# Copying the weighted sums first and issuing the maxima's transfer behind the second exponential, in a fused attention and expert kernel

## The chip, the cores and the metric

The kernel runs as one program on one core of a Trainium2 chip. The metric is device time in microseconds of one execution; lower is better.

## The reference

```python
def reference(...):                       # x, ctx: 16 sequences x 128 tokens x 128
    # cross-attention, H = 16 heads of HD = 8
    q = layernorm(x);  Q = q @ Wq.T + bq;  K = ctx @ Wk.T + bk;  V = ctx @ Wv.T + bv
    scores = einsum('bhqd,bhkd->bhqk', Q, K) / sqrt(HD)
    attn = softmax(scores, axis=-1)
    x = x + tanh(g_xattn) * (einsum('bhqk,bhkd->bhqd', attn, V) @ Wo.T + bo)
    # 8 experts, 128 -> 512 -> 128, top 2 of the gate softmax
    f = layernorm(x);  s = softmax(f @ gate_w + gate_b);  wf = s where in the top 2, else 0
    out = 0
    for i in range(8):
        y = relu(f * wf[i] @ w1[i] + b1[i]) @ w2[i] + b2[i]
        out = where(wf[i] > 0, y, out)
    return x + tanh(g_ffn) * out
```

The last expert chosen for a token overwrites the others, so one expert per token is enough.

## The kernel before

All inputs are float32. The program is written by hand for each engine, with semaphores between them; each engine works through its own list in the order in which the code stands.

The work has three parts. A **front** (to about 25 us, and again inside the loop) normalises x, projects queries, keys and values in four chunks of four sequences, and stores bf16 parts of queries and keys into two stacks, `qst` and `kst` (tile names `q_stack`, `k_stack`), by transfers that the sync engine issues. An **attention loop** of `STEPS` = 21 steps treats 16 sequences, one per step, in a pipeline over steps. A **second part** (second layer norm, gate, scatter of rows by expert, 23 tiles of expert matmuls, scattered output) follows, and its first pieces (`CHOOSE`, `WEIGH`, `PLACE`) lie in the loop's later steps.

In step n the loop handles five sequences at different stages, which `items(n)` gives as q, m, s, v, h:

- q = n: TensorE computes scores in two halves (`scores`, line 1032), VectorE takes the maximum of each row and head pair (`maxima`, line 694), GpSimd splits it into two bf16 numbers (`split_max`, lines 404 and 405).
- m = n - 1: TensorE turns the maxima into rows (line 1080), **ScalarE copies them out of PSUM (line 546) and issues an 8 KB transfer that writes them into the query stack (line 549)**.
- s = n - 3: TensorE computes the shifted scores, keys by queries, with the stored maxima as further rows of the product (`shifted_scores`, line 1044; the wait for the stored rows is ahead of half 0), and ScalarE takes the exponential of each half (line 535).
- v = n - 4: TensorE multiplies the exponentials with the values (line 1075), ScalarE copies these weighted sums (line 567, `oT`), TensorE turns them (line 1108), VectorE divides by the sums (lines 826 and 829).
- h = n - 5: TensorE turns the weighted heads (line 1083), ScalarE copies them (line 570, `headsT`), TensorE projects them (line 1112), VectorE adds x (line 834).

The turned maxima, the weighted sums and the turned heads share one PSUM bank (`act_bank`). So ScalarE waits for all three matmul results of the step ahead of its first copy, and TensorE waits for all three copies ahead of the next step's weighted sums (lines 1066 to 1068). The scores and shifted scores share three pairs of banks in turn: the first half of scores of a step takes the pair that the second exponential of the step before has read, the second half of scores the pair of the step's first exponential.

In each step TensorE's order is: shifted scores half 0, scores half 0, weighted sums, turned maxima, turned heads, shifted scores half 1, scores half 1, front work, turned weighted sums, projection, gate products. VectorE's order is: maxima half 0, gate work, moments, maxima half 1, evacuations of the front (`take_rest`, line 649), then a wait for TensorE's turned sums, projection and gate products of this step, and then the weighted heads, the sum with x, the gate products (line 658). ScalarE's is in the diff; behind the second exponential come `high` and `turn_out` in steps 2 and 6 (`FRONT_K`: the high part of the projected keys, line 490) and `high` and `values` in steps 3 and 7 (`FRONT_Q`). Step 4 and step 8 have the gate products of the chunk (`FRONT_G`).

From step 16 on there are no scores, and both exponentials stand ahead of the copies. Maxima are copied in steps 1 to 16, weighted sums in steps 4 to 19, heads in steps 5 to 20. A copied maximum waits for the transfer of two steps before (two buffers `nmaxT`).

Of the kernel before, what the change touches and what calls it, by code (L numbers as in the profile page):

```python
# [47 lines left out]
def build(nc, io):  # L48
# [7 lines left out]
    with ExitStack() as ctx:  # L56
# [3 lines left out]
        def sem(name):  # L60
            return ctx.enter_context(nc.semaphore(name))

        packs = {n: sb(f"{n}_pack", [P, sum(w for _, w in fields)], dt)
                 for n, fields, dt in (("first", FIRST_PACK, fp32), ("value", VALUE_PACK, fp32), ("late", LATE_PACK, fp32),
                                       ("half", HALF_PACK, bf16), ("row", ROW_PACK, fp32))}

        def field(pack, fields, name, width=None):
# [7 lines left out]
        wv = field("value", VALUE_PACK, "wv")  # L75
        wox = field("late", LATE_PACK, "wo", XW)
        (_, wog, gate_w, centre, wo_rows, bo_col, expert_no, region, upto, tiles_no, token_no, row_no, spare) = (
            field("late", LATE_PACK, n) for n, _ in LATE_PACK)
        upto = upto.rearrange("p (e f) -> p e f", e=EXPERTS)
        identb, before = (field("half", HALF_PACK, n) for n, _ in HALF_PACK)  # L80
        box = field("row", ROW_PACK, "bo", XW)
        _, bog, gate_b, gate_in = (field("row", ROW_PACK, n) for n, _ in ROW_PACK)
        gates = sb("gates", [P, 2])
        junk = sb("junk", [P, 1])
# [132 lines left out]
        def wait(eng, s, value):  # L217
            if value > 0:
                eng.wait_ge(s, value)
# [4 lines left out]
        def tok(u):  # L224
            return slice(u * QLEN, (u + 1) * QLEN)

        def seq_of(n):
            return n // CHUNK, tok(n % CHUNK)
# [7 lines left out]
        def items(n):  # L236
            return [n - lag if 0 <= n - lag < SEQS else None for lag in (0, LAG_MT, LAG_S2, LAG_PV, LAG_HT)]
# [236 lines left out]
        def _(act):  # L474
# [11 lines left out]
            def high(n, c):  # L486
                act.wait_ge(s_proj[n], c + 1)
                if c >= RING:
                    act.wait_ge(s_stack[n][c - RING], ALL_STACK)
                A(part[n][c % RING][:, 0, :], front_bank(n, c), ACT.Identity, bias=bk if n == "k" else bq)\  # L490
                    .then_inc(s_high[n], 1)
# [5 lines left out]
            def turn_out(c):  # L497
                act.wait_ge(s_xt, c + 1)
                wait(act, s_xg, c - RING + 1)
                A(xnT[c % RING][:, :], turned_bank(c), ACT.Copy).then_inc(s_xtc, 1)  # L500

            def values(c):
                act.wait_ge(s_v, c + 1)
                for r in range(2):
                    at = r * (VZ + VW)
                    ins = A(vall[:, chunk(c), :, at:at + HD].rearrange("p b j d -> p (b j) d"),
                            value_bank(c).rearrange("p (m r d) -> p m r d", r=2, d=HD)[:, :, r, :], ACT.Copy)
                ins.then_inc(s_vc, 1)
# [22 lines left out]
            def exponent(s, t):  # L531
                if t == 0:
                    wait(act, s_pv, s - 1)
                act.wait_ge(s_s2, HALVES * s + t + 1)
                A(probs[s % 2][:, t].rearrange("p h g q -> p (h g q)"), pairs[home["shifted", s, t]][:, :], ACT.Exp,  # L535
                  scale=HD ** -0.5).then_inc(s_exp, 1)

            def gate_exp(g):
                act.wait_ge(s_shift, g + 1)
                A(escore[:, group(g), :], shifted[:, group(g), :], ACT.Exp).then_inc(s_gexp, 1)  # L540

            def store_max(m):
                wait(act, s_mrow[m % 4], 16 * (m // 4))
                if m >= 2:
                    act.wait_ge(s_mrow[(m - 2) % 4], 16 * ((m - 2) // 4 + 1))
                A(nmaxT[m % 2][:, :], max_turned, ACT.Copy).then_inc(s_mtc, 1)  # L546
                c, u = seq_of(m)
                act.wait_ge(s_mtc, m + 1)
                act.dma_start(qst[6:P:32, c, :, u], nmaxT[m % 2][:, :]).then_inc(s_mrow[m % 4], 16)

            for n in range(STEPS):
                q, m, s, v, h = items(n)
                if s is not None:
                    exponent(s, 0)
                if s is not None and n >= SEQS:
                    exponent(s, 1)
                if v is not None:
                    act.wait_ge(s_pv, v + 1)
                if m is not None:
                    act.wait_ge(s_mt, m + 1)  # L560
                if h is not None:
                    act.wait_ge(s_ht, h + 1)
                if m is not None:
                    store_max(m)
                if v is not None:
                    wait(act, s_ott, v - 1)
                    A(oT[v % 2][:, :, :], pv_out, ACT.Copy).then_inc(s_ot, 1)  # L567
                if h is not None:
                    wait(act, s_wo, h)
                    A(headsT[:, :], heads_turned, ACT.Identity, bias=bv).then_inc(s_htc, 1)  # L570
                if s is not None and n < SEQS:
                    exponent(s, 1)
                if n in FRONT_K:
                    high("k", FRONT_K[n])
                    turn_out(FRONT_K[n])
                if n in FRONT_Q:
                    high("q", FRONT_Q[n])
                    values(FRONT_Q[n])
                if n in CHOOSE:
                    gate_exp(CHOOSE[n])  # L580
                if n == 18:
                    gate_exp(2)
# [631 lines left out]
```

## Time and profile before

| | us |
|---|---|
| three timed runs: median (lowest, highest) | 180.81 (178.98, 181.09) |
| the profiled execution, its own time | 178.68 |
| its span, first to last instruction | 176.8 |
| of it busy: TensorE, VectorE, ScalarE, GpSimd | 129.4, 123.6, 96.8, 89.0 |
| mean granted clock of TensorE, share of full | 0.909 |

The attention loop takes 25 to 110 us of the span. The profiled execution is one run; its span leaves out what lies ahead of the first instruction and behind the last. Times of instructions count from the span's start. An idle time in brackets stands ahead of the instruction in its line, with what ended it. A matmul's end is modelled.

### The profile page before, as it was taken

The page shows a single profiled execution, that of the slowest core. Times are in us where ns is not written, and L with a number is a line of the kernel's source. Part 1 is how long each engine was busy: PE and PEld are TensorE (multiplying, and loading weights), DVE is VectorE, ACT ScalarE, POOL GpSimd, SP SyncE. Part 2 cuts the span into 40 slices and gives each one's busy share as a digit, 9 for nine tenths or more (in the row PEclk, how much of TensorE's full clock was granted, in tenths as well). Part 3 has the DMA queues.
Part 4 walks back from the last instruction along what each step waited for, and adds up shares of the span by engine and source line. Part 5 has one row for each costly group of instructions (what it writes and reads, how often), then busy time and mean ns, then how long its engine had stood idle before and what let it go on. Part 6 is the DMA issues. An engine that isn't in the chain of part 4 may idle for free. (4 is left out here: it accounts for less than half of the span.)

```text
span 176.8 us, 5181 instructions
## 1 busy us (share of the span) xinstructions
PE 129.4 (73%) x1654; PEld 103.7 (59%) x1655; DVE 123.6 (70%) x437; ACT 96.8 (55%) x236; POOL 89.0 (50%) x153
## 2 busy tenths in 40 slices
PE   7799446877979777777876762005998899999960
PEld 2256432656667655554554641004997899999950
DVE  4668487776766899999996588887314766766530
ACT  3245300775678566666366750244766777777710
POOL 8558636344434432238236712737005885665662
PEclk9999955899999999999799999555599999999998
DMA  5999997316630659992000100014222431001100
GB/s 144 263 306 231 234 221 208 93 50 171 180 87 9 184 130 329 399 410 97 22 19 6 38 34 17 19 46 111 61 71 67 112 102 46 25 28 44 33 0 0
DMA packets 18354, 20.53 MB, mean 116 GB/s; under 512 B 3012, under 2 KB 15815, under 8 KB 18132
## 3 DMA queue, kind: packets, MB, share of 16 engines
q1 hardware_dynamic: 15640, 16.83, 34.3%
q0 software_dynamic: 1248, 2.23, 3.9%
q10 hardware_dynamic: 1440, 1.14, 2.2%
q8 instruction: 14, 0.23, 0.6%
q14 instruction: 12, 0.10, 0.2%
HBM read 10.88 MB, written 3.35 MB: 80 GB/s over the span
## 5 line engine op out<-in xcount | busy, mean ns | idle before, releaser
L694 DVE TENSOR_REDUCE smax<-pair 128x8 f32<-128x1024 f32 x32 | 38.7, 1217 | 4.8 <-PE pair L1032 4.4
L535 ACT ACTIVATE probs<-pair 128x1024 f32<-128x1024 f32 x32 | 32.5, 1024 | 5.3 <-PE pair L1044 4.4
L470 POOL DMA_INDIRECT out<-k_stack,token x23 | 23.2, 1008 | 21.6 <-DVE k_stack L914 11.1
L603 ACT ACTIVATE k_stack<-pair,q_stack 128x128 f32<-128x128 f32 x74 | 21.6, 367 | 12.3 <-PE pair L1135 12.3
L1135 PE MATMUL pair<-q_stack 128*128 128x128 f32 x184 | 26.1, 289 | 0.0
L1135 PEld LDWEIGHTS pair<-q_stack 128*128 128x128 f32 x184 | 24.1, 204 | 0.0
L404 POOL CAST nmax<-smax 128x16 bf16<-128x16 f32 x16 | 3.1, 196 | 39.6 <-DVE smax L694 39.4
L398 POOL DMA_INDIRECT rows_dram<-routed,rowpos x16 | 16.1, 1004 | 13.1 <-DVE rowpos L767 9.7
L1075 PE MATMUL bank<-probs,vall 128*18 128x128 f32 x512 | 18.0, 283 | 0.0
L1108 PE MATMUL bank<-first_pack,oT 128*128 128x128 f32 x32 | 6.5, 285 | 13.9 <-ACT oT L567 13.9
L1032 PE MATMUL pair<-k_stack,q_stack 64*128 64x128 bf16 x256 | 13.6, 238 | 3.7 <-issue 2.5
L1145 PE MATMUL bank<-wexp,k_stack 128*128 x104 | 14.7, 287 | 0.7 <-DVE k_stack L908 0.7
L897 DVE COPY q_stack<-wexp 128x516 f32 x18 | 8.1, 448 | 9.3 <-issue 8.1
L1075 PEld LDWEIGHTS bank<-probs,vall 128*18 128x18 f32 x512 | 13.1, 101 | 2.0 <-issue 0.2
L546 ACT ACTIVATE nmaxT<-bank 32x128 bf16<-32x128 bf16 x16 | 4.2, 264 | 18.2 <-PE bank L1083 8.8
L1145 PEld LDWEIGHTS bank<-wexp,k_stack 128*128 128x128 f32 x104 | 13.5, 203 | 0.9 <-issue 0.9
L591 ACT ACTIVATE q_stack<-q_stack 128x128 f32<-128x128 f32 x23 | 11.4, 500 | 4.0 <-DMA q_stack<-rows_dram 4.0
L1108 PEld LDWEIGHTS bank<-first_pack,oT 128*128 128x128 f32 x32 | 3.3, 140 | 16.6 <-issue 16.6
L1044 PE MATMUL pair<-q_stack,k_stack 64*128 64x128 bf16 x256 | 12.6, 222 | 0.5 <-ACT probs L535 0.3
L1032 PEld LDWEIGHTS pair<-k_stack,q_stack 64*128 64x128 bf16 x256 | 9.2, 104 | 5.4 <-issue 2.8
L567 ACT ACTIVATE oT<-bank 128x256 f32<-128x256 f32 x16 | 6.2, 384 | 9.8 <-ACT nmaxT L546 8.0
L1145 PE MATMUL pair<-wexp,k_stack 128*128 x80 | 10.8, 278 | 0.7 <-ACT k_stack L603 0.7
(169 smaller groups left out, 269.5 us busy)
## 6 DMA issues: line engine op xcount, KB each, us to landing
wexp<-in_wexp SPq DMA_DIRECT2D x8, 514.0 KB, 7.8
k_stack<-k_part SPq DMA_DIRECT2D x24, 128.0 KB, 3.6
q_stack<-q_part SPq DMA_DIRECT2D x24, 128.0 KB, 2.9
q_stack<-rows_dram SPq DMA_DIRECT2D x23, 72.0 KB, 1.9
x<-in_x SPq DMA_DIRECT2D x4, 256.0 KB, 8.0
ctxT<-in_ctxT SPq DMA_DIRECT2D x3, 256.0 KB, 9.3
q_stack<-in_zeros SPq DMA_DIRECT2D x6, 128.0 KB, 3.4
rows_dram<-late_pack SPq DMA_DIRECT2D x1, 576.0 KB, 5.6
```

What stands on the lines that cost most here:

```text
L398: pool.indirect_dma_start(rows_dram, bass.IndirectOffsetOnAxis(ap=rowpos[:, t:t + 1], axis=0), routed[:, t, :], None).then_inc(s_scat if t ...
L470: pool.indirect_dma_start(io["out"], bass.IndirectOffsetOnAxis(ap=token[:, t:t + 1].bitcast(u32), axis=0), result[t], None, bounds_check=T ...
L535: A(probs[s % 2][:, t].rearrange("p h g q -> p (h g q)"), pairs[home["shifted", s, t]][:, :], ACT.Exp, scale=HD ** -0.5).then_inc(s_exp, 1)
L591: A(scaled[t % R], rows[t][:, 0:D], ACT.Identity, bias=rows[t][:, SHIFT_AT:SHIFT_AT + 1], scale=rows[t][:, SCALE_AT:SCALE_AT + 1]).then_in ...
L603: ins = A(hidT[t % R][:, c, :], bank[1 + t % 2][:, c * P:(c + 1) * P], ACT.Relu, bias=w1cur[t % R][:, HID + c:HID + c + 1])
L694: V.reduce_max(smax[q % 2][:, :, CHUNK * t:CHUNK * (t + 1)], pairs[home["score", q, t]][:, :].rearrange("p (h g k) -> p h g k", h=2, g=CHU ...
L1032: ins = M(out[:, at:at + P], qst[rows64(hp), c, g, u], kst[rows64(hp), c, g, u], start=True, stop=True)
L1044: ins = M(out[:, at:at + P], kst[rows64(hp), c, g, u], qst[rows64(hp), c, g, u], start=True, stop=True)
L1075: ins = M(pv_out[32 * j:32 * j + VZ, half, :], vall[:, v, CHUNK * half + j, VZ * r:VZ * (r + 1)], probs[v % 2][:, half, r, j, :], start=r ...
L1108: ins = T(pv_turned[:, half * P:(half + 1) * P], oT[v % 2][:, half, :], ident)
L1135: ins = M(out, w1cur[t % R][:, c * P:(c + 1) * P], rowsT[t % R], start=True, stop=True)
L1145: ins = M(out_place(t), hidT[t % R][:, c, :], wexp[:, ds(e, 1), c * D:(c + 1) * D].rearrange("p a d -> p (a d)"), start=c == 0, stop=c == ...
```

## The change

Within a step ScalarE copied the maxima and issued their transfer, then copied the weighted sums, then the heads, then took the second exponential. Now it copies the weighted sums, the heads and the maxima in this order, takes the second exponential (in steps 3 to 15), and then issues the transfer. The waits ahead of the copies stay as they are; the wait for the copy's own completion stays ahead of the issue. Steps without the second exponential at that place issue the transfer right behind the copies.

```diff
--- before.py
+++ after.py
@@ -539,11 +539,13 @@
                 act.wait_ge(s_shift, g + 1)
                 A(escore[:, group(g), :], shifted[:, group(g), :], ACT.Exp).then_inc(s_gexp, 1)
 
-            def store_max(m):
+            def copy_max(m):
                 wait(act, s_mrow[m % 4], 16 * (m // 4))
                 if m >= 2:
                     act.wait_ge(s_mrow[(m - 2) % 4], 16 * ((m - 2) // 4 + 1))
                 A(nmaxT[m % 2][:, :], max_turned, ACT.Copy).then_inc(s_mtc, 1)
+
+            def store_max(m):
                 c, u = seq_of(m)
                 act.wait_ge(s_mtc, m + 1)
                 act.dma_start(qst[6:P:32, c, :, u], nmaxT[m % 2][:, :]).then_inc(s_mrow[m % 4], 16)
@@ -560,16 +562,18 @@
                     act.wait_ge(s_mt, m + 1)
                 if h is not None:
                     act.wait_ge(s_ht, h + 1)
-                if m is not None:
-                    store_max(m)
                 if v is not None:
                     wait(act, s_ott, v - 1)
                     A(oT[v % 2][:, :, :], pv_out, ACT.Copy).then_inc(s_ot, 1)
                 if h is not None:
                     wait(act, s_wo, h)
                     A(headsT[:, :], heads_turned, ACT.Identity, bias=bv).then_inc(s_htc, 1)
+                if m is not None:
+                    copy_max(m)
                 if s is not None and n < SEQS:
                     exponent(s, 1)
+                if m is not None:
+                    store_max(m)
                 if n in FRONT_K:
                     high("k", FRONT_K[n])
                     turn_out(FRONT_K[n])
```

## Rows read from the trace of the kernel before

**Rows 1.** Busy time by stretch; the columns name themselves.

```profile
41.00:64.30 23.30, 19.26 (x370) 14.77 (x366) 18.00 (x37) 16.06 (x30) 9.65 (x21) 1.00 0.45 121
64.30:95.90 31.60, 23.48 (x480) 17.10 (x474) 30.08 (x114) 19.57 (x37) 12.52 (x23) 0.95 0.55 190
95.90:110.00 14.10, 8.41 (x155) 6.28 (x155) 9.87 (x59) 6.64 (x14) 5.84 (x6) 1.00 0.07 23
```

**Rows 2.** ScalarE in order of time, step 9: start us, length us.

```profile
62.10 0.27 ACT L546 ACTIVATE nmaxT<-bank 32x128 bf16<-32x128 bf16 x1 [0.56 <-PE bank L1083]
62.40 0.53 ACTq L549 DMA_DIRECT2D q_stack<-nmaxT  x1
62.97 0.38 ACT L567 ACTIVATE oT<-bank 128x256 f32<-128x256 f32 x1 [0.61 <-ACT nmaxT L546]
63.25 0.36 ACT L570 ACTIVATE headsT<-bank,first_pack 128x128 f32<-128x128 f32 x1
63.50 2.12 ACT L535 ACTIVATE probs<-pair 128x1024 f32<-128x1024 f32 x2
...
66.44 0.27 ACT L546 ACTIVATE nmaxT<-bank 32x128 bf16<-32x128 bf16 x1 [0.82 <-PE bank L1083]
```

**Rows 3.** TensorE in order of time, the same step and the next.

```profile
63.50 0.41 PE L1108 MATMUL bank<-first_pack,oT 128*128 128x128 f32 x2 [1.01 <-ACT oT L567]
...
64.58 0.40 PE L1032 MATMUL pair<-k_stack,q_stack 64*128 64x128 bf16 x8
```

**Rows 4.** VectorE in order of time, its pauses (in brackets).

```profile
40.65 0.26 DVE L826 RECIPROCAL rsum<-bank 128x16 f32<-128x16 f32 x1 [0.86 <-PE bank L963]
...
42.99 1.22 DVE L694 TENSOR_REDUCE smax<-pair 128x8 f32<-128x1024 f32 x1 [0.52 <-PE pair L1032]
44.73 0.26 DVE L826 RECIPROCAL rsum<-bank 128x16 f32<-128x16 f32 x1 [0.52 <-PE bank L1112]
...
47.33 1.22 DVE L694 TENSOR_REDUCE smax<-pair 128x8 f32<-128x1024 f32 x1 [0.36 <-PE pair L1032]
...
49.96 0.75 DVE L649 SCALAR_TENSOR_TENSOR k_rest<-pair,first_pack,k_part 128x512 f32<-128x512 f32 x1 [1.32 <-ACT k_part L490]
...
60.22 0.26 DVE L826 RECIPROCAL rsum<-bank 128x16 f32<-128x16 f32 x1 [0.74 <-PE bank L963]
...
64.27 0.26 DVE L826 RECIPROCAL rsum<-bank 128x16 f32<-128x16 f32 x1 [0.22 <-PE bank L1112]
...
97.13 0.26 DVE L826 RECIPROCAL rsum<-bank 128x16 f32<-128x16 f32 x1 [1.27 <-PE bank L1112]
```

**Rows 5.** Step 6 in order of time: TensorE's projection, ScalarE's evacuation.

```profile
47.21 1.13 PE L944 MATMUL pair<-ctxT,first_pack 128*128 128x512 f32 x2
...
49.23 0.70 ACT L490 ACTIVATE k_part<-pair,first_pack 128x512 bf16<-128x512 f32 x1
```

**Rows 6.** ScalarE and its queue at the start, in order of time.

```profile
1.68 1.28 ACT L479 ACT_TABLE_LOAD   x1 [1.68 <-PEq L1204]
1.75 0.39 ACTq L480 DMA_DIRECT2D value_pack<-in_value  x1
```

**Rows 7.** Issue, landing (query stack, 25 to 100 us), first read.

```profile
66.73 0.55 ACTq L549 DMA_DIRECT2D q_stack<-nmaxT  x1
...
DMA to landing us min/median/max: 2.3/2.7/3.6
...
73.06 0.40 PE L1044 MATMUL pair<-q_stack,k_stack 64*128 64x128 bf16 x8
...
75.82 0.27 ACT L546 ACTIVATE nmaxT<-bank 32x128 bf16<-32x128 bf16 x1 [1.24 <-PE bank L1083]
```

**Rows 8.** Expert stage: a stretch with TensorE's granted clock (third last), and pieces of the chain.

```profile
121.90:125.90 4.00, 4.00 (x19) 4.00 (x20) 2.09 (x9) 2.34 (x8) 1.30 (x3) 0.50 0.26 74
...
122.34 1.73 PE pair L1135 x8
...
127.77 0.89 PE pair L1135 x8
```

## The prediction

> **What bounds the kernel now.** I read the busy time by stretch first, then ScalarE and TensorE in order of time through a plain step, then every pause of VectorE with what ended it. The change touches only the attention loop, some 25 to 110 us of the span. The stretches [rows 1] show two different regimes in it. From 64.3 to 95.9 us VectorE is busy 30.08 of 31.60 us, and the only wait listed for it there is 0.2 us, which is the one at 64.27 that opens the stretch [rows 1, 4]: nothing that ScalarE does earlier can shorten this part. From 41 to 64.3 us it is busy 18.00 of 23.30, and from 95.9 to 110 us 9.87 of 14.10. Gains must come from those pauses (and from the end of step 4, just before 41 us).
>
> What fills the pauses is a loop through ScalarE and TensorE. In a plain step [rows 2] the copy of the maxima starts at 62.10, the issue of its transfer occupies ScalarE's queue from 62.40 to 62.95, the copy of the weighted sums starts only at 62.97, the heads' at 63.25, the second exponential at 63.50. TensorE turns the weighted sums at 63.50 and can start the next first half of scores only at 64.58, when that exponential is done [rows 3]; the weighted sums of the next sequence and the turned heads follow, and the next copy of maxima starts at 66.44: 4.34 us around, of which 0.87 us (62.97 - 62.10) is the copy of the maxima and the issue, ahead of work that VectorE is waiting for.
>
> **What the change does to a step.** No instruction is added or removed. I count all times from the moment at which the first of the three copies may start.
> - The copy of the weighted sums starts 0 us after it instead of 0.87, the heads' 0.28 instead of 1.15. So TensorE's turning of the sums and the output projection can end 0.87 us earlier; VectorE's weighted heads hang on both.
> - The second exponential started at 1.40 (63.50 - 62.10). Now it comes behind three copies and no issue: 0.28 + 0.25 (the pitches in [rows 2]) + 0.17 to 0.27 (the maxima's copy lasts 0.27; neighbours overlap by about 0.1) = 0.70 to 0.80. It gains 0.60 to 0.70; I take 0.70.
> - The maxima are out of their bank at about 0.8 instead of 0.27. Who waits for that is TensorE ahead of the next step's weighted sums, and it waits for the heads' copy too, which ended at 1.51 and now ends at 0.64. No cost.
> - The issue of the transfer, 0.55 us of the queue, now stands between the second exponential and what follows it: the next step's first exponential, or the evacuation of projected keys in steps 2 and 6, or that of queries in steps 3 and 7. If it runs while the exponential executes, it costs nothing; if it starts only when the exponential ends, it takes 0.60 us back from what follows. The trace of before has one place like it: at the start, the issue at 1.75 us ran while the table load of the activation ahead of it in program order ran from 1.68 to 2.96 [rows 6]. So I take 0, and keep 0.60 as the other end. In the loop before it could not overlap, because it waited for the copy just ahead of it.
> - The transfer itself starts later: at about 0.8 (or 1.8 with the other end) instead of 0.30. Its reader is two steps on: issued at 66.73, first read by TensorE at 73.06, 6.3 us later [rows 7]. Transfers into the query stack land in 2.3 to 3.6 us [rows 7]. Later by 0.5 to 1.5 us, and with steps shorter by some 0.5 each, 3.3 us or more remain in the tightest place. I take 0.
>
> **The sum, pause by pause**, in the order of [rows 4]. "Lead" is how far VectorE runs ahead of its old time.
> 1. End of step 4: it waits 0.86 us until 40.65 for the gate products, which TensorE does behind the turned sums. The sums' copy comes 0.87 earlier, so the pause goes: lead 0.84 (a little is left for the latency).
> 2. Step 5: the 0.52 ahead of 42.99 is TensorE working without a break from those products on; it stays, with the lead. The 0.52 ahead of 44.73 waits for the projection, which gains another 0.87: it goes, lead 1.35.
> 3. Step 6: the 0.36 ahead of 47.33 hangs on scores behind the second exponential, which by now is 0.84 + 0.70 = 1.55 early; VectorE takes 0.20 of it: lead 1.55.
> 4. Step 6: VectorE waits 1.32 us for the high part of the keys, which ScalarE starts at 49.23, long after the second exponential of that step. TensorE's projection of the keys starts at 47.21 and takes 1.13 [rows 5], so it would be ready 0.9 us earlier; ScalarE's order is what holds it. With the issue hidden this gains another 0.70: lead 2.25. With the issue not hidden, 0.
> 5. Step 7 has the same kind of wait (for the queries), but its chain is VectorE's own maxima, projection, evacuation, and holds no issue. 0.
> 6. Step 8: 0.74 ahead of 60.22, as in 1: +0.72, lead 2.97.
> 7. Step 9: 0.22 ahead of 64.27: +0.22, lead 3.2.
> 8. The saturated stretch carries the lead unchanged.
> 9. Step 16: VectorE waits 1.27 us until 97.13 for the projection. There the maxima of the last sequence are copied ahead of the sums for the last time; by then ScalarE and TensorE have run ahead of VectorE. So the sums are copied early by the lead, by 0.87, and by the 0.4 or more that VectorE's pause leaves them to run ahead: the whole 1.27 goes, lead 4.5.
> Steps 17 to 20 have no maxima and keep their pauses. Everything behind (second layer norm, scatter, the experts, the output) hangs on that chain and shifts as a whole. The stacks that the third chunk's scores need are stored long before, so they do not hold step 8.
>
> Total 4.5 us with the issue hidden, 3.8 without. Against the profiled execution's own 178.68 us that gives 174.2. The three timed runs lie above it (178.98 to 181.09, median 180.81), so against their median the forecast is 180.81 - 4.5 = **176.3 us**.
>
> **The rivals.**
> - *The issue doesn't hide.* Item 4 gives nothing: 3.8 us, 177.0 us, right at the edge of 2% (3.6 us). For it: in the loop before, ScalarE did nothing else during an issue [rows 2]. Against: [rows 6]. Chance 0.17.
> - *The lead is eaten in the front steps.* If in steps 6 and 7 something else of the front chain comes last (GpSimd's normalised rows or parts, TensorE's order, the stores of the third chunk), the 2.25 us won by then is lost, and 0.72 + 0.22 + 1.27 = 2.2 us are left: 178.6 us. For it: five engines meet in these two steps, and I followed only the last wait of each. Against: the projection of keys has 0.9 us to spare [rows 5]. Chance 0.20.
> - *The transfer becomes the wait.* It is issued later, and beside it the eight loads of expert weights run in the loop's middle. Where the landing takes more than about 5 us, TensorE waits at the first shifted scores of a step. The old trace bounds the landing at 6.3 us, as TensorE did not wait for it then. At that bound, two steps would take 1.4 (issue) + 6.3 + 2.8 (73.06 to the next copy at 75.82) = 10.5 us, against 9.4 now (75.82 - 66.44 [rows 2, 7]): 0.55 a step, over five steps 2.8 us. That leaves 1.7 of the gain: 179.1 us, no change. As the page DMA: Bandwidth & Descriptors of the Trainium skill (Rules for kernel authors) puts it, a transfer is to be issued early, the compute done, and the wait placed late; by that rule this reordering is the wrong way round. The slack in [rows 7] speaks against it. Chance 0.10.
> - *The clock comes back later (slower).* At the start of the expert stage TensorE runs at 1.2 instead of 2.4 GHz (granted 0.50 at 121.9 to 125.9 us), after a stretch in which it was mostly idle. A group of eight expert matmuls took 1.73 us there and 0.89 from 127.8 us on [rows 8], 0.84 more at the low level. This kernel's forecast gain is eaten when the low level lasts 5 groups longer, and beyond 10 groups it is slower by 2%: 185 us. The change does not touch that stretch except to shift it. Chance 0.07.
> - *Nothing:* the order does not set the pauses, or a wait I did not see does; 180 to 181 us. Chance 0.08.
>
> **How the numbers follow.** The forecast as it stands has 0.38. Two per cent is 3.6 us, and that is about what a measurement of this kernel can tell from no change (its runs spread over 2.1). Faster by over 2%: nearly all of the forecast, half of the first rival, a little of the second: 0.5. Within 2%: most of the rivals two, three and five and half of one: 0.42. Slower: 0.08. The range: from the forecast's gain and a run as quick as the lowest of before, 178.98 - 4.5 = 174.5, to the rivals that keep 1 us of the gain, 179.8; left out are the last two rivals and a gain of over 4.5 us against the lowest run.
>
> **What would show it.** In the changed kernel, the projection of step 16 ends about 4.5 us earlier than at 97.0 us; VectorE has no pause at the ends of steps 4, 5, 8 and 9; the saturated stretch is as long as before; the issue of the maxima's transfer lies within the second exponential's time; the high part of the keys in step 6 starts at 47.0 (47.7 if the issue doesn't hide); from the last scores on, each piece has the length it had. What would make it wrong: a wait for stored maxima at the first shifted scores, a pause of VectorE in steps 6 and 7 that grew by as much as the others shrank, or an expert stage of another length.

## The result, and the profile after

The changed kernel takes 175.21 us (median of ten runs, 172.38 to 178.72) against 180.19 us (178.98 to 181.28) for the kernel before, timed beside it (in the same session): 5.0 us between the medians. The ratio is 0.9633, 95% interval 0.9571 to 0.9695, so 3.0 to 4.3% faster. The ratio leaves out runs over 1.5% above the fastest, and many of the changed kernel's were; between medians it is 0.972. Later sessions put the two medians 6.9 us (173.75 against 180.67) and 6.35 us (174.23 against 180.58) apart. The forecast was 4.5 us. The direction and the place of the gain hold; the size is off, and the ratio times 180.81 us, 174.2 us, lies below the stated range (174.5 to 179.8). The profiled execution took 173.62 us, its span 171.8 us (before 178.68 and 176.8).

The plain step 9 of the changed kernel, on ScalarE in order of time (start us, length us); its rows of before are [rows 2]:

```profile
58.35 0.38 ACT L567 ACTIVATE oT<-bank 128x256 f32<-128x256 f32 x1 [0.56 <-PE bank L1087]
58.63 0.36 ACT L570 ACTIVATE headsT<-bank,first_pack 128x128 f32<-128x128 f32 x1
58.88 0.25 ACT L546 ACTIVATE nmaxT<-bank 32x128 bf16<-32x128 bf16 x1
59.03 1.00 ACT L535 ACTIVATE probs<-pair 128x1024 f32<-128x1024 f32 x1
59.16 0.53 ACTq L551 DMA_DIRECT2D q_stack<-nmaxT  x1
59.97 1.02 ACT L535 ACTIVATE probs<-pair 128x1024 f32<-128x1024 f32 x1
61.95 0.38 ACT L567 ACTIVATE oT<-bank 128x256 f32<-128x256 f32 x1 [0.96 <-PE bank L1087]
```

The second exponential starts 0.68 us behind the first copy (before 1.40). The issue runs from 59.16 to 59.69 entirely inside it, and the next step begins 3.60 us later instead of 4.34.

VectorE's pauses, in order of time; they answer to [rows 4], and the first, third, sixth and seventh no longer are pauses:

```profile
39.31 0.26 DVE L830 RECIPROCAL rsum<-bank 128x16 f32<-128x16 f32 x1
...
41.65 1.22 DVE L698 TENSOR_REDUCE smax<-pair 128x8 f32<-128x1024 f32 x1 [0.53 <-PE pair L1036]
42.79 0.25 DVE L830 RECIPROCAL rsum<-bank 128x16 f32<-128x16 f32 x1
...
45.20 1.22 DVE L698 TENSOR_REDUCE smax<-pair 128x8 f32<-128x1024 f32 x1 [0.24 <-PE pair L1036]
...
47.07 0.75 DVE L653 SCALAR_TENSOR_TENSOR k_rest<-pair,first_pack,k_part 128x512 f32<-128x512 f32 x1 [0.56 <-ACT k_part L490]
...
56.51 0.23 DVE L830 RECIPROCAL rsum<-bank 128x16 f32<-128x16 f32 x1
...
60.19 0.26 DVE L830 RECIPROCAL rsum<-bank 128x16 f32<-128x16 f32 x1
...
78.00 1.23 DVE L698 TENSOR_REDUCE smax<-pair 128x8 f32<-128x1024 f32 x1 [0.64 <-PE pair L1036]
...
92.78 0.26 DVE L830 RECIPROCAL rsum<-bank 128x16 f32<-128x16 f32 x1 [0.59 <-PE bank L1116]
```

Two rows are not as forecast: step 16 keeps a pause of 0.59 us (92.78), and a new one of 0.64 us stands at 78.00, inside the saturated stretch (it follows a fall of the clock, told at e1).

The busy time by stretch, as [rows 1] (steps 4 to 9, 9 to 16, 16 to 20; the granted clock is third from the end):

```profile
39.50:60.20 20.70, 19.60 (x380) 14.95 (x376) 17.73 (x38) 15.85 (x31) 10.25 (x22) 1.00 0.50 133
60.20:91.60 31.40, 24.87 (x472) 17.62 (x468) 29.46 (x112) 18.38 (x36) 12.63 (x23) 0.89 0.54 198
91.60:105.70 14.10, 8.50 (x155) 6.26 (x155) 10.44 (x63) 6.38 (x14) 6.01 (x6) 0.96 0.08 24
```

TensorE is now busy 19.60 of 20.70 us in the first stretch (before 19.26 of 23.30): its idle time there has shrunk from 4.0 to 1.1 us.

**Step times.** The start of VectorE's reciprocal (line 826, after 830) marks each step. Its distances repeat to 0.02 us between traces, except where TensorE's clock fell to 0.50 and VectorE had to wait. The shortest of the traces of each kernel, in us (for step 12 of the changed kernel that of the experiments e4 and e10; its own three show 3.77 to 4.20):

| from step | 4 | 5 | 6 | 7 | 8 | 9 | 10 | 11 | 12 | 13 | 14 | 15 | sum to 16 | 16 to 19 |
|---|---|---|---|---|---|---|---|---|---|---|---|---|---|---|
| before | 4.08 | 5.90 | 5.47 | 4.12 | 4.05 | 5.42 | 4.87 | 4.78 | 3.47 | 5.37 | 4.87 | 3.45 | 55.9 | 9.70 |
| changed | 3.48 | 4.94 | 5.47 | 3.30 | 3.68 | 5.35 | 4.87 | 4.77 | 3.47 | 5.36 | 4.87 | 3.11 | 52.7 | 9.69 |

That is 3.2 us, and ahead of step 4's reciprocal another 0.8 or so (from the first split of the maxima 15.86, 16.24 and 16.45 us before, 15.12 and 15.39 after): **4.0 us undisturbed**, the start being the roughest part of it. The other 1 to 3 us of the measured 5.0 to 6.9 do not show in these step times; the traces below look for them in the falls of the clock.

### The profile page after: what moved, and what is told of

It reads as the page before. It is cut to its first block, busy times and chain, and to the rows that moved or that the text cites. A ratio compares the mean times of both kernels' runs of the same rounds, so it can differ in the third digit from the quotient of the medians.

```text
span 171.8 us, 5192 instructions
## 1 busy us (share of the span) xinstructions
PE 130.7 (76%) x1654; PEld 103.5 (60%) x1655; DVE 122.9 (72%) x437; ACT 95.0 (55%) x236; POOL 89.1 (52%) x153
## 4 chain that ended last, share of the span: by engine, by line
PE 27%; DVE 27%; issue 14%; POOL 14%; DMA 7%; ACT 6%; SPq 1%; DVEq 1%; POOLq 1%; ACTq 0%
DVE smax L698 10%; POOL out L470 7%; PE pair L1139 5%; DMA ctxT<-in_ctxT 4%; PE bank L1079 3%; PE bank L1149 3%; DVE routed L838 2%; DMA q_stack<-rows_dram 2%; PE pair L1036 2%; ACT probs L535 2%; PE pair L948 2%; PE pair L1048 2%; PE pair L957 2%; POOL token L461 2%; DVE rsum L830 1%
## 5 line engine op out<-in xcount | busy, mean ns | idle before, releaser
L535 ACT ACTIVATE probs<-pair 128x1024 f32<-128x1024 f32 x32 | 31.9, 1012 | 5.7 <-PE pair L1048 5.7
L1079 PE MATMUL bank<-probs,vall 128*18 128x128 f32 x512 | 18.8, 292 | 0.0
L1149 PE MATMUL bank<-wexp,k_stack 128*128 x104 | 14.0, 278 | 0.7 <-DVE k_stack L912 0.7
L1048 PE MATMUL pair<-q_stack,k_stack 64*128 64x128 bf16 x256 | 13.2, 232 | 0.4 <-DVE smax L698 0.4
L1149 PEld LDWEIGHTS bank<-wexp,k_stack 128*128 128x128 f32 x104 | 12.9, 195 | 0.9 <-issue 0.9
L1130 PE MATMUL pair<-first_pack,q_stack 128*128 128x128 f32 x23 | 6.8, 295 | 5.4 <-ACT q_stack L595 4.1
L1048 PEld LDWEIGHTS pair<-q_stack,k_stack 64*128 64x128 bf16 x256 | 7.9, 99 | 4.7 <-issue 1.1
```

The costliest lines, as they stand in the source:

```text
L1048: ins = M(out[:, at:at + P], kst[rows64(hp), c, g, u], qst[rows64(hp), c, g, u], start=True, stop=True)
L1079: ins = M(pv_out[32 * j:32 * j + VZ, half, :], vall[:, v, CHUNK * half + j, VZ * r:VZ * (r + 1)], probs[v % 2][:, half, r, j, :], start=r ...
L1149: ins = M(out_place(t), hidT[t % R][:, c, :], wexp[:, ds(e, 1), c * D:(c + 1) * D].rearrange("p a d -> p (a d)"), start=c == 0, stop=c == ...
```

## The experiments

**e1 and e16: the changed kernel twice more.**

> The changed kernel once more, nothing altered, to see what of its gain of 5.0 us repeats. Theory A (TensorE's clock spreads its runs): in the profiled run of the changed kernel the loop gave 3.5 us, 0.9 us lay ahead of the loop and 0.6 us in the expert stage. The loop's 3.5 to 4.1 us repeat (4.1 when the clock does not fall at 74 us), the other two do not; the ten or so runs spread over 5 us or more and their median lies 4 to 5 us under that of before. Rival B: start and expert stage gain in every run, the loop gives 3.5, the sum is always about 5.

> A third trace of the changed kernel, timed beside e14 and e15. Theory A: step times as in the first two (3.48, 4.95, 5.47, 3.30, 3.69, 5.35 us from step 4 on), falls of the clock only in steps 11 to 15; median 5 to 6.5 us under before. Rival B: a fall in steps 4 to 9 or 16 to 18 too.

Medians 173.75 us (six runs, 173.07 to 175.44; ratio 0.9692, interval 0.9619 to 0.9766) and 174.23 us (0.9685, 0.9630 to 0.9739). The step times repeat; steps 4 to 16 took 53.47, 53.24 and 52.99 us in the three traces. A fall is a stretch in which the granted clock is 0.50 (1.2 GHz) instead of 1.00 (2.4 GHz). In all three traces there is one between 73 and 79 us (step 12 took 4.20, 4.01 and 3.77 us), in none one in steps 4 to 9 or 16 to 18. The first, by stretch:

```profile
72.00:73.00 1.00, 0.08 (x4) 0.03 (x1) 0.93 (x4) 1.00 (x4) 0.28 (x1) 1.00 1.05 416
...
74.00:75.00 1.00, 0.97 (x17) 0.80 (x17) 1.00 (x2) 0.26 (x1) 0.00 (x0) 0.50 1.02 411
...
77.00:78.00 1.00, 0.96 (x17) 0.56 (x17) 0.36 (x3) 0.42 (x2) 0.69 (x2) 0.84 0.45 142
```

It also has a fall at 87.5 to 91 us, which cost nothing (step 15 took 3.12 us). The third trace was at half clock until 38 us, so that step 4 came 2 us late. Of e1's forecasts the repeating gain of the loop came true (from the first split of the maxima to the reciprocal of step 16 3.5 and 4.0 us less than before), and the start and the expert stage did not repeat theirs. The medians were 6.9 us apart, not 4 to 5, and the runs spread over 2.4 us, not 5.

**e5 and e9: the kernel before twice more.**

> The kernel before once more, nothing altered, for a second trace of it. Theory A (what lies outside the loop is the clock's chance): from the first split of the maxima to the reciprocal of step 16 it takes 72.3 us again (the changed kernel took 68.9 and 68.4), and from there to the end 78.7 to 79.0 as in the other kernels, where the first trace of before had 79.7 because its clock came back later. Rival B (the change shortens the expert stage too): 79.6 or more again.

> A third trace of the kernel before. Theory A (in the kernel before TensorE idles 1.0 us in every step, and a fall of its clock in steps 4 to 9 or 16 to 18, where VectorE waits for it, costs 1 to 2 us each): from the reciprocal of step 4 to that of step 16 it takes 55.9 us where the clock does not fall there (second trace without its fall at 40 us: 56.0) and 0.6 to 2 more where it does. Rival B (there is a fixed further difference): 56.5 or more without a fall.

181.10 and 180.72 us. Steps 4 to 16 took 57.19 and 57.78 us, steps 16 to 19 11.69 and 10.47 (first trace 56.48 and 9.70). Each excess lies in a fall of the clock. e5's theory A had no place for them and missed: 73.6 us instead of 72.3 to the reciprocal of step 16, and 81.1 instead of 78.7 to 79.0 from there to the end. The second trace, by stretch:

```profile
41.00:44.00 3.00, 3.00 (x50) 2.16 (x48) 1.87 (x4) 1.02 (x1) 1.26 (x2) 0.53 0.75 201
44.00:46.00 2.00, 0.99 (x20) 0.80 (x20) 1.23 (x1) 1.12 (x4) 0.00 (x1) 1.00 0.78 220
95.00:98.00 3.00, 1.08 (x10) 0.73 (x6) 2.16 (x10) 1.64 (x4) 2.17 (x4) 1.00 0.03 8
98.00:105.00 7.00, 6.38 (x98) 4.55 (x100) 3.40 (x22) 4.12 (x6) 4.25 (x5) 0.53 0.14 45
```

And VectorE around the last of these stretches, the reciprocals of steps 16, 17 and 18:

```profile
98.25 0.26 DVE L826 RECIPROCAL rsum<-bank 128x16 f32<-128x16 f32 x1 [0.92 <-PE bank L1112]
102.93 0.26 DVE L826 RECIPROCAL rsum<-bank 128x16 f32<-128x16 f32 x1 [3.07 <-PE bank L1112]
107.15 0.26 DVE L826 RECIPROCAL rsum<-bank 128x16 f32<-128x16 f32 x1 [0.91 <-PE bank L1112]
```

At 41 us TensorE is busy without a break at 1.2 GHz, and step 4 takes 5.39 instead of 4.08 us. From 98 to 105 us it does so again, and three steps take 2.0 us more. In the third trace the falls lie at 60.5 to 64 us (step 8: 5.39 instead of 4.05) and 98 to 101.5 us (0.4 more in step 15, 0.8 behind step 16). Without them its steps sum to 55.9 us, and rival B of e9 (a fixed further difference) is out. The second trace also settles step 16: its pause is 0.92 us, not the 1.27 of [rows 4], where the clock had fallen from 83 to 87 us (steps 13 to 15 took 0.6 us more). And from the reciprocal of step 19 to the end, 69.2 to 69.4 us in both against 70.0 in the first trace of before and 69.0 to 69.3 in the changed kernel: the expert stage differs by a few tenths.

**e2 and e3: one part of the change each.** e2 issues the transfer right behind the copies (new order, old place of the issue); e3 keeps the maxima's copy first and issues behind the exponential.

```diff
 # e2, against the changed kernel            # e3, against the changed kernel
                 if m is not None:
                     copy_max(m)
+                if m is not None:              + copy_max(m) stands ahead of the
+                    store_max(m)                 weighted sums' copy again
                 if s is not None and n < SEQS:
                     exponent(s, 1)
-                if m is not None:
-                    store_max(m)
```

> Copies in the new order (sums, heads, maxima), the transfer issued right behind them, ahead of the second exponential. Theory A (two parts with separate pauses): the pauses behind the projection go (ends of steps 4, 8, 9, 16), but the second exponential still starts 1.4 us behind the first copy, so plain steps stay at 4.35 us and the wait for the keys in step 6 stays at 1.3 us. Lead at the end of the loop: 0.84 in step 4, 0.7 in steps 8 and 9, 0.7 in step 16: about 2.2 us of the 3.5. Rival B (the issue ahead of the exponential is all): no gain over before, under 0.5 us. Rival C (the order is all): the same 3.5 us as the changed kernel.

> Copies in the old order (maxima, sums, heads), the transfer issued behind the second exponential. Theory A: the sums' copy starts 0.17 to 0.27 us behind the first copy instead of 0, the second exponential at the same 0.7; VectorE's pauses close as in the changed kernel but for that 0.2 us at steps 4 and 16. Loop 3.1 to 3.5 us ahead of before, time within 0.5 us of the changed kernel. Rival: the order of the copies carries half of it, 1.7 us of loop lead are lost.

e2: 177.62 us (0.9852, 0.9791 to 0.9913), e3: 174.86 us (0.9721, 0.9652 to 0.9789). In e3 all step times are those of the changed kernel to 0.1 us, but for step 12 in a fall at 75 us; its median is 1.1 us above the changed kernel's beside it (173.75), more than the 0.5 us expected, though the intervals overlap. In e2 steps 4, 7 and 15 are shorter (3.78, 3.30, 3.12), but step 5 takes 6.44 us, step 9 5.72 and step 13 5.73, longer than before: the second exponential still starts 1.4 us behind the first copy, so what VectorE wins at the end of one step it waits for at the next scores. The place of the issue, alone, gives all of the changed kernel's step times; with it there, the order of the copies adds nothing that these runs resolve. The order alone is worth less than the 2.2 us expected: with 3.47 us put for step 12, in which the clock fell, e2's steps 4 to 16 sum to 55.6 us, 0.3 under before, and some 0.7 us come ahead of them (first split of the maxima at 15.14 us). That its ratio is 1.5% nonetheless I can't derive from its one trace.

**e6: the issue made to wait for the exponential.**

```diff
                 if m is not None:
+                    if s is not None and n < SEQS:
+                        act.wait_ge(s_exp, HALVES * (s + 1))
                     store_max(m)
```

> The changed kernel, with a wait for the second exponential's completion ahead of the issue, so that the issue cannot run beside it (0.6 us of ScalarE's queue behind the exponential in steps 3 to 15). Theory A (item 4 of the prediction): only the keys' evacuation in step 6 feels it, VectorE's pause there goes back from 0.56 to 1.2 us: loop 0.7 us longer than the changed kernel's 68.4 to 68.9. Rival B (the hidden issue is worth more, as first exponentials of the next steps are late too): 1.5 us or more longer.

Step 5 (which ends behind the keys' evacuation of step 6) takes 5.74 instead of 4.94 us, the others up to step 11 are unchanged: 0.8 us, theory A and item 4 of the prediction. ScalarE in step 6, in order of time:

```profile
47.57 1.00 ACT L535 ACTIVATE probs<-pair 128x1024 f32<-128x1024 f32 x1
48.59 0.55 ACTq L551 DMA_DIRECT2D q_stack<-nmaxT  x1
49.24 0.69 ACT L490 ACTIVATE k_part<-pair,first_pack 128x512 bf16<-128x512 f32 x1 [0.68 <-ACT probs L535]
```

The time was 177.69 us (0.9952, 0.9885 to 1.0019), 2.4 us under before beside it (180.10). The changed kernel was not timed beside it, but lay 5.0 to 6.9 us under before elsewhere: e6 lost some 2.6 to 4.5 us and not 0.8. The trace, of a run of 178.59 us, shows where part of that comes from: a wait for stored maxima in step 13, and falls at 78 and 95 us (step 12 took 5.10, step 15 3.46, steps 16 to 19 10.54 us). That 0.6 us of delay has such an effect on the falls I did not expect.

```profile
78.04 0.40 PE L1050 MATMUL pair<-q_stack,k_stack 64*128 64x128 bf16 x8 [1.51 <-DMA q_stack<-nmaxT]
```

**e4: TensorE's wait in step 16.** In the bank that the turned sums share with the ranks, the wait asked for VectorE's finished row places, though the bank is read for the last time when the next bases are made.

```diff
-                    wait(pe, s_routed, len([k for k in PLACE if k < n]))
+                    wait(pe, s_base, len([k for k in PLACE if k < n]))
```

> The changed kernel, with TensorE's wait ahead of the turned sums taken from the last read of the ranks' bank (the new bases) instead of from the finished row places, in steps 12, 16 and 20. Theory A (in step 16 this wait took the place of the issue; item 9 was over-sized for that reason): the row places come 1.0 us after the bases, so TensorE turns the sums of step 16 when ScalarE has copied them, the pause of 0.59 us ahead of VectorE's weighted heads in step 16 goes, 0.6 us faster than the changed kernel; at step 20 VectorE's rowpos is no longer waited for by the last projection (up to 0.7 us more). Rival B: VectorE is late anyway (the pause moves): 0.

VectorE and TensorE's turned sums in step 16 of the changed kernel, then VectorE in e4, and the turned sums in e4:

```profile
90.61 0.17 DVE L768 TENSOR_TENSOR bases<-bank,bases 128x8 f32<-128x8 f32 x1
...
91.60 0.17 DVE L771 CAST rowpos<-place 128x4 uint32<-128x4 f32 x1
...
92.03 0.41 PE L1112 MATMUL bank<-first_pack,oT 128*128 128x128 f32 x2 [1.07 <-DVE rowpos L771]
```

```profile
91.53 0.17 DVE L771 CAST rowpos<-place 128x4 uint32<-128x4 f32 x1
...
92.16 0.26 DVE L830 RECIPROCAL rsum<-bank 128x16 f32<-128x16 f32 x1
```

```profile
91.39 0.41 PE L1112 MATMUL bank<-first_pack,oT 128*128 128x128 f32 x2 [0.70 <-ACT oT L567]
```

TensorE no longer waits for rowpos; the pause is gone and step 15 takes 2.57 instead of 3.11 us. 173.15 us (0.9608, 0.9526 to 0.9690), 0.6 us under the changed kernel beside it (173.75), as expected, though the intervals overlap. Its trace has no fall from step 4 to step 19 (step 12: 3.47 us), and neither has that of e11, which has the same edit. The extra at step 20 did not come (from the reciprocal of step 19 to the expert stage's first scaled rows, 13.01 against 13.03 to 13.08 us).

**e7, e8 and e13: spare matmuls in TensorE's idle time.** In e7 and e8 they stand behind the weighted sums of steps 10, 11, 14 and 15, on the changed kernel and on e4; in e13 ahead of the turned sums, on the kernel before. (The edits are written out here without their helper.)

```diff
+                if n in (10, 11, 14, 15):          # e7, e8, ahead of the turned maxima
+                    for k in range(4):
+                        M(act_bank[:, 448:512], ident, ident[:, 0:64], start=True, stop=True)
...
+                if n in (4, 5, 8, 9, 16, 17):      # e13, into the pair that comes next
+                    pair_free(("shifted", s + 1, 0))
+                    for k in range(3):
+                        M(pairs[home["shifted", s + 1, 0]][:, 0:64], ident, ident[:, 0:64], start=True, stop=True)
```

> The changed kernel with four spare float32 matmuls of 64 columns (results unused) on TensorE ahead of the turned maxima in steps 10, 11, 14 and 15, where TensorE idles 1.0 us each. Theory A (the idle time that the faster ScalarE leaves TensorE in the saturated stretch lets its clock fall, which costs VectorE a pause of 0.6 us at 78 us): with the gaps filled the clock does not fall near 74 and 88 us, loop 0.4 to 0.7 us shorter than 68.4 to 68.9, and the runs spread less. Rival B: the clock falls all the same, no difference. Rival C: the spare matmuls delay the turned maxima, up to 0.3 us slower.

> The wait for the bases and the spare matmuls together. Theory A: both gains add where the clock would have fallen, loop 67.2 us as with the wait alone (whose profiled run had no fall in the loop), median at or up to 0.5 us under that kernel's 173.15. Rival B: the spare matmuls only add work, 0.3 us slower than the wait alone.

> The kernel before, with three spare float32 matmuls of 64 columns (results unused) in the 1.0 to 1.6 us in which TensorE waits for the copy of the weighted sums, in steps 4, 5, 8, 9, 16 and 17. Theory A (falls of the clock behind this idle time cost the kernel before 1 to 3 us a run): no fall near 40, 60 and 98 us, reciprocal of step 4 to that of step 16 55.9 to 56.5 us, of step 16 to 19 9.70 us instead of 10.5 to 11.7, median 1.5 to 2.5 us under that of before. Rival B (the falls come whatever TensorE does, or cost nothing): no difference, or slower by what the spare matmuls delay.

e7: 175.09 us (0.9860, 0.9773 to 0.9947), e8: 174.81 us (0.9817, 0.9693 to 0.9940). They lie 5.0 and 5.3 us under before beside them (180.10), where the changed kernel lay 5.0 to 6.9 and e4 7.5 us under: no gain, in e8 rather a loss. In e7 the clock stayed at 1.00 through steps 4 to 18, yet step 12 still took 4.15 us, because TensorE waited for the stored maxima. ScalarE's queue and then TensorE:

```profile
70.26 0.53 ACTq L551 DMA_DIRECT2D q_stack<-nmaxT  x1
...
77.01 0.40 PE L1048 MATMUL pair<-q_stack,k_stack 64*128 64x128 bf16 x8 [1.79 <-DMA q_stack<-nmaxT]
```

In e8 the same wait was 2.57 us, a fall followed it, and step 12 took 5.20 us. e13: 178.66 us beside 180.58, 1.9 us between medians, though the ratio, 0.9958 (0.9902 to 1.0015), tells no difference. Its trace has no fall at 40 or 60 us and one at 97 to 100.5 us (steps 16 to 19 10.71 us). So theory A came true in part, and its price of the falls is not shown.

**e10, e11 and e12: the expert loads paced.** The eight loads of 514 KB wait for the first shifted scores of steps 9 to 16 in turn: on the changed kernel, on e4, and on the kernel before.

```diff
             for e in range(EXPERTS):
+                sp.wait_ge(s_s2, HALVES * (6 + e) + 1)
                 sp.dma_start(wexp[:, e, :], io["wexp"][e * P:(e + 1) * P, :]).then_inc(s_wexp, 16)
```

> The changed kernel, with the eight loads of expert weights issued one per step, each behind the first shifted scores of steps 9 to 16, instead of all at once. Theory A (beside the loads the 8 KB transfer of the maxima takes 6.1 to 6.8 us, so it is the last wait of TensorE in step 13 or 14, and the idle time lets the clock fall): no wait for stored maxima, reciprocal of step 8 to 9 takes 3.47 us instead of 4.0 to 4.2, loop 67.9 us, 0.5 to 1 us faster than the changed kernel's 173.75 to 175.2. Rival B (the clock falls for TensorE's idle time behind VectorE all the same): no difference.

> The wait for the bases in place of the row places, and the paced loads, together. Theory A: both gains, loop 67.2 us in nearly every run, median 172.0 to 172.8. Rival B: paced loads do nothing, 173.15 as with the wait alone.

> The kernel before with the paced loads, nothing else. Theory A (before, the transfer had 6.3 to 6.9 us until its reader and the loads cost nothing): within 0.5 us of before. Rival B (the loads also held the kernel before, in step 13 at 78.15 us): 1 us or more faster than before.

e10: no wait for stored maxima is left in its trace, step 12 takes 3.48 us, steps 4 to 16 52.71 us, but the median is 174.80 us (0.9655, 0.9614 to 0.9696), no better than the changed kernel. e11: 173.25 us (0.9565, 0.9528 to 0.9601) with runs from 172.80 to 173.51 us only, the narrowest spread and the lowest ratio of the study; its median is that of e4. e12: 180.82 us, 0.9999 (0.9947 to 1.0051): the loads cost the kernel before nothing. Its trace has falls at 40.5 and 98.5 us again (step 4 took 5.51 us, steps 16 to 19 11.63 us).

**e14 and e15: half of the steps each.** `copy_max` and `store_max` stand in the new places where n < 10 (e14) or n >= 10 (e15), in the old place otherwise.

> New order in steps 1 to 9, old order from step 10 on. Theory A (the saturated stretch gains nothing from the order, step 16 only 0.33 us clean): step times of the changed kernel up to step 9, of before from there; undisturbed loop 0.4 us longer than the changed kernel's 52.7; the falls at 98 us are back, those at 40 and 60 are gone: median 0.5 to 2 us above the changed kernel. Rival B (every step gives a share): half of the gain, 2.5 us above it.

> Old order in steps 1 to 9, new order from step 10 on. Theory A: undisturbed only 0.3 to 0.5 us faster than before, and no fall at 98 us: median 0.5 to 2 us under before. Rival B (half of the gain): 2.5 us under before.

e14: 174.20 us (0.9649, 0.9590 to 0.9707), beside it the changed kernel 174.23. e15: 179.44 us (0.9914, 0.9860 to 0.9967), 1.1 us under before. All of the gain that these runs resolve comes from the steps up to 9, as the argument from VectorE's pauses says; the saturated steps give none. But the falls went otherwise than expected. e14 had one at 74 to 78 us (step 12 took 4.52 us), with the old order there. The fall expected for e14 at 98 us did not come, although steps 16 to 18 have the old order, and e15, with the new order there, had falls at 60 and 90 us and none at 98. So what decides on a fall in steps 16 to 18 is not the order in those steps alone.

## Why the prediction was wrong in size

- **Where the gain comes from: right.** VectorE's pauses, not the saturated stretch; e14 against e15 shows it. The second rival (the lead is eaten in steps 6 and 7) is out: step 5 took 4.94 us instead of 5.90, step 6 5.47 as before.
- **Items 1 to 3 and 5 to 8: right to 0.15 us each.** A pause in a step shortens the distance from the reciprocal before it, so item 1 is the 0.8 ahead of step 4 (forecast 0.84), item 2 the 0.60 from 4 to 5 (0.51), items 3 and 4 together the 0.96 from 5 to 6 (0.90), item 5 the 0.00 from 6 to 7 (0), item 6 the 0.82 from 7 to 8 (0.72), item 7 the 0.37 from 8 to 9 (0.22), item 8 the 0.1 from 9 to 15 (0).
- **Item 4, the hidden issue: right.** It ran inside the exponential in each of steps 3 to 15; e6 prices it at 0.8 us (forecast 0.70). The first rival is out. The page Perfetto Trace Analysis of the Trainium skill (DVE / Act Engine Instruction) states that the sequencer is ready for the next instruction once it has pushed the one before into the wait queue. The row at 59.16 us, inside the activation of 59.03 to 60.03, agrees with it.
- **Item 9, step 16: wrong, mis-sized.** 1.27 us were forecast; the step gave 0.34. The pause in the trace was swollen by a fall of the clock (0.92 in the second trace), and of that 0.59 remains, because TensorE waits for VectorE's row places ahead of the turned sums. I had not followed that wait, though it stands in the code; e4 shows it. Undisturbed, the sum is 4.0 us, not 4.5.
- **The clock: the step that failed in the total.** I treated its falls as a matter of the expert stage, with 0.84 us per group, and put those in the loop at nothing without a reason. In the loop they cost the kernel before 0.6 us in steps 13 to 15 of its first trace, 1.3 us at step 4 or 8 and 0.8 to 2.0 us behind step 16 in each of the two others, and the changed kernel 0.3 to 0.7 us at step 12. By the means of three traces each, steps 4 to 16 differ by 57.15 - 53.23 = 3.9 us, steps 16 to 19 by 10.62 - 9.69 = 0.9, ahead of step 4 0.8 (without the third trace of the changed kernel), the rest 0.3: 5.9 us. This divides up the difference of six traces; it doesn't show that the medians differ for that reason.
- **Not the amount of low clock over the whole run.** For 74 executions of the kernel before and 24 of the changed one span and mean granted clock are on record. Twice the span times the missing share of the clock gives the time at 1.2 GHz: 37.1 us before, 36.3 after. Among the executions with 36 to 39 us of it the kernels took 180.0 us (17) and 174.7 us (9), still 5.4 us apart. So what is gained beyond the 4.0 us comes, as far as the six traces show it, from where the falls lie: at the low clock were 6.8 us of the loop behind step 4 on the mean before, where VectorE waited for TensorE, and 4.6 us after, where it mostly did not.
- **The transfer: the row was the wrong one.** I took 2.3 to 3.6 us from [rows 7], which is the landing of other transfers, issued by the sync engine. Already in the kernel before the one issued at 66.73 moved its bytes between 70 and 71 us. Beside the expert loads TensorE's reader started 6.1 to 6.8 us behind the issue, having waited for it (e4, e6, e7, e8), so the slack of 6.3 us was none. In the changed kernel a weight load of TensorE waited 0.3 to 0.6 us for it in each of the three traces:

```profile
74.00 0.37 PEld L1048 LDWEIGHTS pair<-q_stack,k_stack 64*128 64x128 bf16 x8 [0.56 <-DMA q_stack<-nmaxT]
```

VectorE's pace hid that. The rule of the Trainium skill that the prediction cites (DMA: Bandwidth & Descriptors, Rules for kernel authors: issue early, wait late) agrees with these traces: with the issue in its old place none of the three traces of before shows TensorE waiting for the stored maxima, with the later issue it was TensorE's last wait in e4, e6, e7 and e8, for 1.0 to 2.6 us.

Open: why a fall comes in one run and not in the next, and why the faster early steps keep the later ones from it. Filling TensorE's idle time took the falls at 40 and 60 us away in one trace and left the one at 97. Whether a kernel without any fall would show just the 4.0 us was not tried.

## What to carry to other kernels

An issue of a transfer that waits for the copy just ahead of it held the whole queue of its engine for 0.6 us here; put one long instruction between them and the issue can run beside it, as it did here beside an exponential of 1.0 us. The transfer then starts later, and its reader may have to wait. Add up gains over the pauses of the saturated engine, but take each pause from more than one trace, and follow each wait behind the one that you remove into the code, guards of shared banks too. For the slack of a transfer use the time that its own reader waited under the traffic at that place, not the landing of its neighbours.

## What was unexpected of the hardware

The reader of the 8 KB transfer of the maxima started 6.1 to 6.8 us behind its issue while eight loads of 514 KB were under way (issue 70.26, reader 77.01, having waited 1.79 us), though in the kernel before its bytes had moved about 1.3 us behind the issue at 90.83 us, with no such load under way. Falls of TensorE's clock to 1.2 GHz for 3 to 7 us came in the middle of the loop after idle times of 0.8 to 2.6 us, in the same few places of a kernel, but not in every run, and not after every such idle time.
